# Between two layers of a four-layer kernel: the order of conditions and loads on one queue, and a second PSUM place

### What does this kernel compute?

```python
def _L2_cond_ref(x, weight, adapter_ids):
    w = weight[adapter_ids]
    return jnp.einsum('bsi,boi->bso', x, w)

def _L3_cond_ref(u, log_dt, C, log_A_real, A_imag, D, length):
    Bq, Hq, Lq = u.shape
    K = _get_kernel(log_dt, C, log_A_real, A_imag, Lq)
    n = 2 * Lq
    kf = jnp.fft.rfft(K, n=n)
    uf = jnp.fft.rfft(u, n=n)
    y = jnp.fft.irfft(uf * kf[None], n=n)[..., :Lq]
    y = y + u * D[:, None]
    mask = (jnp.arange(Lq)[None, :] < length[:, None]).astype(u.dtype)
    return y * mask[:, None, :]
...
x = x + _L2_cond_ref(x, L2_cond_weight, itok_B_3_7)
x = x + _L3_cond_ref(x, L3_cond_log_dt, L3_cond_C, L3_cond_log_A_real, L3_cond_A_imag, L3_cond_D, itok_B_78_3631)
```

### Which lines change?

Three things. `wait_for_stores` tests the conditions on the slots from 67 down to 64 instead of up. SyncE's loads for channels 2 and 3 are reordered: the strip of channel 2 and the x of channels 2 and 3 are issued ahead of channel 2's grouped pieces. And the turned left half has two places in PSUM, by the channel's parity, so that a turn waits for the readers of two channels before, not of one (the first turn of channel 1 waits for none).

```diff
-        p_u = pairs[1]
+        p_u = [pairs[1][:, i * HALF:(i + 1) * HALF] for i in range(2)]
...
                 def wait_for_stores(stored, each):
                     for n in range(2):
                         sp.wait_ge(stored[n], each * (FULL // 2 + 1))
-                    for s in range(FULL, SLOTS):
+                    for s in reversed(range(FULL, SLOTS)):
                         with sp.If(taken > s):
                             sp.wait_ge(stored[s % 2], each * (s // 2 + 2))
...
                 for h in range(2):
                     load_half(h, slice(HALF, D), x3_loaded[h])
-                for n in range(XS):
-                    if n > 0:
+                load_t(2, 0)
+                load_channel(2, 2)
+                load_channel(3, 3)
+                load_xt(2, 0)
+                for n in range(1, XS):
+                    if n > 1:
                         load_t(n + 1, (n + 1) % 2)
-                    load_channel(n + 2, (n + 2) % XS)
+                        load_channel(n + 2, (n + 2) % XS)
                     load_xt(n + 2, n % 2)
...
                 def turn(h, slot, n):
                     pe.wait_ge(x3_loaded[slot], 16 * n)
-                    pe.wait_ge(left_ready, h)
-                    pe.wait_ge(d_taken, h)
+                    pe.wait_ge(left_ready, h - 1)
+                    pe.wait_ge(d_taken, h - 1)
                     for k in range(KH):
-                        last = pe.transpose(p_u[:, k * P:(k + 1) * P],
+                        last = pe.transpose(p_u[slot % 2][:, k * P:(k + 1) * P],
                                             x_sb[:, slot, k * P:(k + 1) * P], keep["ident"][:])
...
                 pe.wait_ge(left_loaded[1], 16)
-                pe.wait_ge(left_ready, 1)
-                pe.wait_ge(d_taken, 1)
                 turn_left(1).then_inc(left_turned, 1)
```

More of the change, by code:

```diff
@@ L1104, in u_hi @@
                     act.wait_ge(d_ready, h + 1)
-                    act.copy(v_raw[:], p_u[:, MID:2 * MID]).then_inc(v_taken, 1)
-                    act.copy(u_parts[par][0][:, 0:KH, :].rearrange("p k b -> p (k b)"), p_u[:, 0:HALF]
+                    act.copy(v_raw[:], p_u[par][:, MID:2 * MID]).then_inc(v_taken, 1)
+                    act.copy(u_parts[par][0][:, 0:KH, :].rearrange("p k b -> p (k b)"), p_u[par]
                              ).then_inc(left_hi_ready, 1)
@@ L1141, in left_hi @@
                     act.wait_ge(left_turned, h + 1)
-                    act.copy(u_parts[h][0][:, 0:KB // 2, :].rearrange("p k b -> p (k b)"), p_u[:, 0:HALF]
+                    act.copy(u_parts[h][0][:, 0:KB // 2, :].rearrange("p k b -> p (k b)"), p_u[h]
                              ).then_inc(left_hi_ready, 1)
                     act.wait_ge(d_ready, h + 1)
-                    act.copy(v_raw[:], p_u[:, MID:2 * MID]).then_inc(v_taken, 1)
+                    act.copy(v_raw[:], p_u[h][:, MID:2 * MID]).then_inc(v_taken, 1)
                 left_hi(0)
@@ L1701, in u_lo @@
                     dve.wait_ge(v_taken, h + 1)
-                    dve.tensor_tensor(d_raw[:], p_u[:, 0:MID], v_raw[:], ALU.subtract).then_inc(d_taken, 1)
+                    dve.tensor_tensor(d_raw[:], p_u[par][:, 0:MID], v_raw[:], ALU.subtract).then_inc(d_taken, 1)
                     hi, lo = [part[:, 0:KH, :].rearrange("p k b -> p (k b)") for part in u_parts[par]]
-                    dve.tensor_tensor(lo, p_u[:, 0:HALF], hi, ALU.subtract).then_inc(left_ready, 1)
+                    dve.tensor_tensor(lo, p_u[par], hi, ALU.subtract).then_inc(left_ready, 1)
                     right_lo(h, par)
@@ L1734, in left_lo @@
                     hi, lo = [part[:, 0:KB // 2, :].rearrange("p k b -> p (k b)") for part in u_parts[h]]
-                    dve.tensor_tensor(lo, p_u[:, 0:HALF], hi, ALU.subtract).then_inc(left_ready, 1)
-                    dve.tensor_tensor(d_raw[:], p_u[:, 0:MID], v_raw[:], ALU.subtract).then_inc(d_taken, 1)
+                    dve.tensor_tensor(lo, p_u[h], hi, ALU.subtract).then_inc(left_ready, 1)
+                    dve.tensor_tensor(d_raw[:], p_u[h][:, 0:MID], v_raw[:], ALU.subtract).then_inc(d_taken, 1)
                 def d_lo(h):
@@ L2061, in turn_left @@
                     for k in range(KH):
-                        last = pe.transpose(p_u[:, k * P:(k + 1) * P], x_sb[:, h, k * P:(k + 1) * P], keep["ident"][:])
+                        last = pe.transpose(p_u[h][:, k * P:(k + 1) * P], x_sb[:, h, k * P:(k + 1) * P], keep["ident"][:])
                     return last
```

### What did one profiled run look like?

One profiled execution on the slowest core, in us unless ns is written; L12 is line 12 of the kernel. 1 busy time (PEld: TensorE's weight loads), 2 busy tenths in 40 slices (PEclk: granted clock), 3 DMA queues, 4 the chain that ended last, 5 costly groups with the idle time before them and its releaser, 6 DMA issues.

```text
span 2320.5 us, 41495 instructions
## 1 busy us (share of the span) xinstructions
PE 2297.2 (99%) x12066; PEld 1988.7 (86%) x12067; DVE 1030.4 (44%) x1951; ACT 650.6 (28%) x1007; POOL 662.0 (29%) x585
## 2 busy tenths in 40 slices
PE   8999999999999999999999999999999989999999
PEld 7888888888888888888888888888888879999998
DVE  6853333333333333333321121111211149999998
ACT  3422222222222222222222212212212224444444
POOL 2211111111111111111153150423200017777775
PEclk9999999999999999999999999999999999999999
DMA  5622233333222223333255464555444459999997
GB/s 191 224 82 66 88 88 88 91 88 92 82 77 85 56 87 87 88 88 91 91 191 166 125 187 122 154 158 158 117 124 122 118 164 317 316 319 316 317 317 246
DMA packets 313313, 346.97 MB, mean 150 GB/s; under 512 B 158323, under 2 KB 216756, under 8 KB 313268
## 3 DMA queue, kind: packets, MB, share of 16 engines
q1 hardware_dynamic: 108996, 210.90, 29.0%
q10 hardware_dynamic: 198640, 118.26, 17.6%
q0 software_dynamic: 5632, 17.24, 2.3%
HBM read 225.22 MB, written 121.08 MB: 149 GB/s over the span
## 4 chain that ended last, share of the span: by engine, by line
PE 98%; DMA 1%; DVE 0%; issue 0%; POOL 0%; ACT 0%; SPq 0%; ACTq 0%; POOLq 0%; DVEq 0%
PE pair L1791 12%; PE pair L1793 11%; PE pair L1792 11%; PE pair L1998 10%; PE pair L2000 10%; PE pair L1999 10%; PE pair L2051 10%; PE pair L1859 4%; PE pair L2056 4%; PE pair L1916 3%; PE pair L2042 2%; PE pair L1828 2%; PE pair L1864 2%; PE pair L1830 2%; PE pair L1829 2%; PE pair L2025 1%
## 5 line engine op out<-in xcount | busy, mean ns | idle before, releaser
L1998 PE MATMUL pair<-w,x_hi 128*128 x1040 | 404.7, 389 | 0.8 <-POOLq L890 0.8
L1999 PE MATMUL pair<-w,x_hi 128*128 x1040 | 404.6, 389 | 0.0
L2000 PE MATMUL pair<-w,x_lo 128*128 x1040 | 404.6, 389 | 0.0
L1791 PE MATMUL pair<-x_hi,m_hi 128*128 128x512 f32 x1024 | 404.1, 395 | 0.0
L1793 PE MATMUL pair<-x_hi,m_lo 128*128 128x512 f32 x1024 | 399.4, 390 | 0.0
L1792 PE MATMUL pair<-x_lo,m_hi 128*128 128x512 f32 x1024 | 399.2, 390 | 0.0
L1663 DVE TENSOR_TENSOR x_lo<-x_raw,x_hi 128x1024 fp32r<-128x1024 f32 x65 | 89.2, 1373 | 324.5 <-ACT x_hi L1060 324.5
L966 ACT ACTIVATE x_out<-pair,b 128x512 f32<-128x512 f32 x128 | 88.2, 689 | 511.2 <-PE pair L1916 511.2
L1998 PEld LDWEIGHTS pair<-w,x_hi 128*128 128x128 f32 x1040 | 195.3, 188 | 41.7 <-issue 1.2
L1999 PEld LDWEIGHTS pair<-w,x_hi 128*128 128x128 f32 x1040 | 195.3, 188 | 40.4
L2000 PEld LDWEIGHTS pair<-w,x_lo 128*128 128x128 f32 x1040 | 195.3, 188 | 40.4
(11 more groups left out here) (366 smaller groups left out, 4132.8 us busy)
## 6 DMA issues: line engine op xcount, KB each, us to landing
x_raw<-x_dram SPq DMA_DIRECT2D x132, 256.0 KB, 3.4
x_dram<-x_out ACTq DMA_DIRECT2D x260, 128.0 KB, 3.4
x_raw<-xt_dram SPq DMA_DIRECT2D x64, 512.0 KB, 6.0
x_dram<-x_out ACTq DMA_DIRECT2D x128, 256.0 KB, 2.6
out_dram<-out_sb ACTq DMA_DIRECT2D x63, 512.0 KB, 5.8
x_sb<-x_dram SPq DMA_DIRECT2D x62, 512.0 KB, 7.1
t_raw<-kpad_dram SPq DMA_DIRECT2D x64, 384.0 KB, 4.1
t_raw<-kpad_dram SPq DMA_DIRECT2D x64, 320.0 KB, 5.8
```

Of the source, the lines that this page charges most:

```text
L1791: pe.matmul(out, w_hi, v_hi, start=start, stop=False)
L1998: pe.matmul(out, slot_hi[:, k, :], hi, start=(k == 0), stop=False)
L1999: pe.matmul(out, slot_hi[:, k, :], lo, start=False, stop=False)
L2000: last = pe.matmul(out, slot_lo[:, k, :], hi, start=False, stop=(k == KB - 1))
```

### How fast was the old version?

| | |
|---|---|
| time, median of 3 runs | 2324.0 us (2323.95 to 2324.48) |
| profiled execution, its span | 2321.94 us, 2320.5 us |
| TensorE busy, mean granted clock | 2297.2 us (99%), 0.997 |
| last product of layer 2 starts | 1890.45 us |
| TensorE waits behind it: L2062, L2071, L2071, L2025, L2042 | 3.6, 1.1, 0.4, 2.6, 2.2 us |
| granted clock from 1895, 1901, 1905, 1912, 1920, 1930 us on | 0.50, 0.99, 1.00, 0.67, 0.92, 1.00 |
| 1930 to 1960 us: busy TensorE, VectorE, GpSimd; DMA share | 30.00, 30.00, 21.02 us; 0.94 |

### Faster or slower?

New time over old: 1.0018, so close to no change.

The changed kernel took 2327.43 us (median of 20 runs, 2325.72 to 2330.34) against 2323.47 us: a ratio of 1.0018, 95% interval [1.0012, 1.0024]. It is about 4 us slower (by the interval, 2.8 to 5.6); 4.5 us faster was forecast. From GpSimd's code on, a line of after has a number four higher than in before (L908 is L912, L2042 is L2046); in the runs of the experiments it differs by up to seven.

The account below looks back on a forecast made before the run. TensorE was taken to bound the kernel, waiting in the handover for loads and the strip's low part. Terms: 3.7 us from reordered loads plus 0.8 from the clock, 4.5 us in all, giving 2319.6 us, range 2317.8 to 2321.8.

Parts of the forecast that it names:

- with GpSimd out of its way: Handover to channel 2: VectorE's d_lo ends at about 1914 to 1915, TensorE goes on near 1914.6 instead of 1918.26: 3.7 us.
- the strongest way to end slower: Channel 2's grouped pieces land 5 us later, VectorE's turn holds up its later work: 2326 us; chance of slower 0.02.
- The strip: Channel 2's strip, issued near 1901.6 instead of 1907.09, lands near 1907.5; GpSimd ends its split near 1913 instead of 1918.
- The conditions: Slot conditions before the first turn: it starts about 0.5 us earlier, but ScalarE comes free later; nearly nothing for TensorE.
- The second PSUM place: Turned left half: the place's readers were done before each turn came up, so a second place gains nothing.
- The clock: TensorE from 1912 to 1930: the wait's lower clock cost some 1.6 us; half counted as gain, 0.8 us.

### Why was the prediction wrong?

The forecast was 2319.6 us, 4.5 us faster; the change made the kernel 4.0 us slower (2327.43 against 2323.47 us).

**The main cause.** The new order of loads puts channel 2's strip and channel 3's x, 1.2 MB, ahead of the four grouped pieces that bring the right half of channel 2's x. The pieces land 5.0 us later (VectorE's turn of them starts 23.05 instead of 18.07 us behind layer 2's last product). VectorE's program goes on with the finish of channel 0 (four operations that complete and mask its result) and then the low parts of channel 2, last of them d_lo, the low part of the operand of the first convolution products. The delay carries d_lo into GpSimd's split of channel 3's strip, where it takes 3.37 us; with that split held back it took 0.41. TensorE, which needs d_lo, goes on at 31.43 instead of 27.42 us: 4.0 us later, as much as was measured. With the load order alone put back, the kernel took 2323.53 us beside 2323.19 before.

**The step that failed: "with GpSimd out of its way" d_lo ends at about 1914 to 1915 us, so that TensorE goes on 3.7 us sooner.** I moved GpSimd's split of channel 2's strip forward and left VectorE's chain where it had been, though that chain begins with the very load that the change moves back. d_lo ended 31.2 us behind layer 2, where 1914 to 1915 on the clock of the profile before is 23.2 to 24.2. Nor was GpSimd out of its way: its next split was. I had named the pieces' delay as the strongest way to end slower and sized it right (5 us and 2326 us; 5.0 and 2327.43 were measured), but kept it out of the sum and of the range, which ended at 2321.8, and left 2 chances in 100 for slower. What I had not seen at all is the meeting with the next split. The profile before held the warning: d_lo ended only 3 us before the strip's low part that released TensorE, so that 5 us could not be hidden.

**It didn't have to cost.** With channel 0's finish ahead of the turn on VectorE and the pieces just as late (23.30), d_lo ended at 26.16, TensorE went on at 26.37, and the kernel took 2322.77 us beside 2323.36. With channel 3's x alone put behind the pieces, the turn came 1.1 us sooner, d_lo ended 0.17 us ahead of the next split, and the time was 2322.07 beside 2323.19. With the next split held until d_lo was through, d_lo took 0.41 us, TensorE went on at 28.09, and the time was 2324.59. So the meeting with the split makes 3.3 of the 4.0 us in the traces, 2.6 of 4.0 by the medians.

**Nor is the delay made up.** I took the danger to be that full DMA queues never make a delay up. They needn't fail for that: between 1930 and 2310 us the profiles of before and after have no wait of TensorE, and from channel 3's convolution on each channel takes 6.41 us in both (first product to first product). An engine without idle time keeps any delay, once suffered, to the end.

**The strip: right, a little less than forecast.** GpSimd finished channel 2's strip 4.1 us sooner (23.05 instead of 27.17 us behind layer 2), where 5 were forecast, and TensorE's wait for channel 3's x fell from 2.6 us to none behind a 0.6 us wait for channel 2's. But the strip had been the last of two conditions by 3.0 us only: with d_lo where it was, no more than that could be gained.

**The conditions: worth nothing, as forecast.** The first turn was to come 0.5 us sooner. It came 3.06 us behind layer 2's last product instead of 3.57 in the changed kernel and 2.95 with channel 2's strip put back behind the pieces; in the other five runs with the conditions reversed it came at 3.46 to 3.63, so the half microsecond isn't shown. The first convolution product came at 5.72 to 5.85 us in all of them, 5.76 before; in the changed kernel ScalarE, with its own conditions, was no sooner free.

**The second PSUM place: right.** No turn had been waiting for the first one; with conditions and places changed but the load order not, the time was that of before within 0.1%.

**The clock: wrong.** I counted 0.8 us back from a shorter wait. The wait grew to 8.7 us, and the convolution behind it took 9.19 us in the profiled execution, against 7.90 before and 6.41 at the full clock. Nor did shorter waits give much back: behind 2.8 us (channel 3's x behind the pieces) the granted clock was 0.78 in the first 2 us of the restart and 0.50 in the next 2, and the convolution took 7.93 us; behind 3.5 us (finish ahead of the turn) it took 9.08, behind 5.2 us (next split held) 7.69, behind 8.1 us (channel 2's pieces issued on ScalarE's queue) 8.17. Each is one execution, and they follow no order of the wait.

### What carries over to other kernels?

Moving a load forward in a full queue moves others back (here a small load by 3.4 us for 704 KB and by 1.1 us for 512 KB): follow the one that loses, through every operation that its reader's engine has in program order behind it, to the engine that sets the end. When two conditions release the bottleneck, bringing the later one forward gains at most the distance to the earlier (here 3.0 us), and both have to be forecast anew. Before a VectorE operation with two SBUF operands is moved in time, look for GpSimd's operations in its new place.

### What did the runs show of the hardware?

- A VectorE subtraction of two SBUF operands that started during a GpSimd operation ended shortly behind it, however long that was: d_lo ended 0.29 us behind GpSimd's t_lo in the changed kernel (1923.36 and 1923.07), 0.28 with the strip behind the pieces, 0.27 behind t_hi before (1914.97 and 1914.70), and took 3.37, 3.37 and 1.58 us, where 0.41 is its length undisturbed. The longer u_lo (0.69 undisturbed) ended 0.54 us behind t_hi in the changed kernel (1920.07 and 1919.53) and took 1.09. The turn, with one operand, started in the middle of a t_lo before the change and kept its 1.10 us. The Trainium skill, "SBUF — State Buffer", section "Who interferes with whom", says that a VectorE instruction with two SBUF inputs contends with a GpSimd instruction that reads SBUF, and that the contention is an exclusive lock; the trace agrees, with 3.37 us for 0.41. The profile shows such a block as busy time, not as a wait.
- A second issuing queue gave the small pieces no way past the large loads: on ScalarE's queue the four pieces took a median of 6.5 us to land; in the changed kernel the eight pieces issued on SyncE's queue at that time took 4.9 to 7.9, median 6.4. The Trainium skill, "DMA: Bandwidth & Descriptors", section "Issuing engines are not separate DMA queues", says that DMAs of all issuers run on the same 16 engines and interleave; the run agrees from 1911 us on (82.5 and 19.8% of the engines for the two queues in the next 2 us). Why the pieces moved next to nothing in the 4 us before, with engines that were not full, stays open. The issues themselves took 0.32 to 1.01 us each and held ScalarE for 3 us.
- The cost in order of bytes was not even: 704 KB of strip ahead of the pieces delayed them by 3.4 us, 512 KB of x by 1.1 us. Why the x cost less per byte stays open.
- After a wait of over 8 us TensorE stayed at the lower clock for 6 us in one execution and 4 in another (channel 2's convolution 9.19 and 8.17 us), and for 6 us after a wait of 3.5 us in a third (9.08 us), so that a single profile can be off by a microsecond here.
